# A graph transformer layer with experts on one core: zero stores spread over the projection, two buffers for left-over tiles, first weights loaded elsewhere

### Which function is being tuned?

```python
xn = layernorm(x)
# graph attention: softmax over the edges of each destination
k, q, v = heads(xn @ Wk.T + bk) @ rel_att, heads(xn @ Wq.T + bq), heads(xn @ Wv.T + bv) @ rel_msg
score = sum(q[dst] * k[src], -1) * rel_pri / sqrt(dk)
attn  = segment_softmax(score, dst)
agg   = segment_sum(v[src] * attn, dst)
x = x + (agg @ Wa.T + ba) * alpha + xn * (1 - alpha) + mix(xn)   # mix: linear attention without softmax
# experts
xf = layernorm(x)
top_w, top_i = top_k(xf @ Wg + bg, 2);  w = scatter(softmax(top_w), top_i)
out = x + sum_e w[:, e] * (gelu(xf @ W1[e] + b1[e]) @ W2[e] + b2[e])
```

### What was edited?

The transfer that zeroed all of `out` at the start becomes one store of 256 rows in each of the 25 projection pairs, issued by ScalarE. Tags and `half` of the left-over tiles get two buffers, and `half` of the next tile is computed ahead of the wait for this tile's output buffers. The weights of the first two experts of the left-over tiles are loaded once the attention's key and value buffers are no longer read, ahead of the turns without attention; for that the buffers are laid out anew, so that these weights lie over the key and value buffers.

```diff
+        kv = [sb(att, f"kv{k}", [P, SLOTS, KVW]) for k in range(UNROLL)]
         acc = sb(att, "acc", [P, NT, SW])
         m_tab = sb(att, "m_tab", [P, NT, H])
-        kv = [sb(att, f"kv{k}", [P, SLOTS, KVW]) for k in range(UNROLL)]
...
-        w1 = sb(root, "w1", [P, NE, HALVES, HID])
-        w2 = sb(root, "w2", [P, NE, HC, D])
-        b2b = sb(root, "b2b", [P, NE, D])
...
-        tag = sb(xp, "tag", [P, 2, TAGS])
-        half = sb(xp, "half", [P, 2, D])
+        half = sb(xp, "half", [P, 2, 2 * D])
+        tag = sb(xp, "tag", [P, 2, 2 * TAGS])
...
+        w_all = sb(xp, "w_all", [P, NE, 2, HALVES * HID])
+        w1 = w_all[:, :, 0, :].rearrange("p e (c n) -> p e c n", c=HALVES)
+        w2 = w_all[:, :, 1, :].rearrange("p e (c n) -> p e c n", c=HC)
+        b2b = sb(xp, "b2b", [P, NE, D])
...
# SyncE
             tiles = sp.value_load(ti[0:1, 3, 0:1], min_val=NE, max_val=MOST)
-            sp.sem_inc(S["tag_free"], 1)
+            sp.sem_inc(S["tag_free"], 2)
...
# GpSimd, ahead of the first addition to out
-            pool.wait_ge(S["zone_out"], 32)
+            pool.wait_ge(S["blank_out"], 16 * (NT // 2))
+            pool.wait_ge(S["zone_out"], 16)
...
# ScalarE
-            act.wait_ge(S["ffn_const"], 5)
-            act.dma_start(out.rearrange("(t p) f -> p t f", p=P), bcast(zrows[:, 0:D].unsqueeze(1), [P, NT, D]))\
-                .then_inc(S["zone_out"], 16)
             act.wait_ge(S["small_in"], 16 * 33)
...
                         ac(hss[:, b, :], hss[:, b, :], ACT.Sqrt, bias=zero_col, scale=1.0 / (DK - 1)).then_inc(S["hstd_ready"], 1)
+                    act.dma_start(out[bass.ds(2 * P * i, 2 * P), :].rearrange("(b p) f -> p b f", p=P),
+                                  bcast(zrows[:, 0:D].unsqueeze(1), [P, 2, D])).then_inc(S["blank_out"], 16)
...
+            act.wait_ge(S["kv_done"], 1)
+            load_weights(0)
+            load_weights(1)
             total = act.value_load(counts[0:1, 2:3], min_val=1, max_val=TURNS)
             with act.Fori(passes, total) as j:
...
-            load_weights(0)
             act.dma_start(b2b[:, :, :], a["L0_ffn_b2"].partition_broadcast(P)).then_inc(b2_in, 16)
-            load_weights(1)
...
# VectorE
             weigh(k1, 1).then_inc(S["vb_ready"], 1)
+            dve.wait_ge(S["vb_ready"], last + UNROLL)
+            dve.sem_inc(S["kv_done"], 1)
...
+            def halve(f, t2, h2):
+                dve.wait_ge(S["tag_in"], 16 * f + 16)
+                dve.wait_ge(S["xs_in"], 16 * f + 16)
+                for b in pairs:
+                    ins = ts(h2[:, b, :], xs[:, b, :], t2[:, b, 6:7], t2[:, b, 5:6], ALU.mult, ALU.add)
+                ins.then_inc(S["xs_half"], 1)
+
+            halve(0, tag[:, 0, :].rearrange("p (b f) -> p b f", b=2), half[:, 0, :].rearrange("p (b f) -> p b f", b=2))
             dve.wait_ge(b2_in, 16)
...
                     lg_ = chain(dve, S["dve_tag"], f, 2)
-                    dve.wait_ge(S["tag_in"], 16 * f + 16)
+                    halve(f + 1, tags(f + 1), halves(f + 1))
+                    now, part = tags(f), halves(f)
                     dve.wait_ge(S["y_free"], f + 1)
                     for b in pairs:
-                        v.tensor_copy(slot_tok[b][:, :], tag[:, b, 0:1])
...
-                    dve.wait_ge(S["xs_in"], 16 * f + 16)
-                    for b in pairs:
-                        ts(half[:, b, :], xs[:, b, :], tag[:, b, 6:7], tag[:, b, 5:6], ALU.mult, ALU.add).then_inc(S["dve_half"], 1)
-                    dve.wait_ge(S["dve_half"], 2 * f + 2)
-                    dve.sem_inc(S["xs_half"], 1)
                     dve.sem_inc(S["tag_free"], 1)
...
+                    dve.wait_ge(S["y_ready"], 2 * f + 2)
```

More of the change, by code:

```diff
@@ L356, in build @@
             kv_ready msk_ready va_ready vb_ready half_summed summed tile_q o_idx o_winin o_kvidx o_gath o_sready o_pready
-            o_vready o_sum o_qfree o_qin over_done zone_out first_ready
+            o_vready o_sum o_qfree o_qin over_done zone_out blank_out first_ready
             fx_in agg_ready agt_ps agt_sb res_ps var2 std2 shift_ready x3_ready x3_ps x3_sb gate_ps gate_d
@@ L361, in build @@
             left tab_ready zero_out xs_in xs_free xs_ps xs_sb h_ps h_sb y_ps y_used y_ready y_free added xs_half
-            tag_in tag_free dve_tag dve_half """.split()
+            tag_in tag_free kv_done dve_tag """.split()
         S = {n: sem(n) for n in names}
@@ L520, in _ @@
             load_tile(1)
-            sp.wait_ge(S["zone_out"], 32)
+            sp.wait_ge(S["zone_out"], 16)
             sp.wait_ge(S["sel_ready"], 1)
@@ L590, in load_tags @@
                 sp.wait_ge(S["tag_free"], f + 1)
-                sp.dma_start(tag[:, :, :], xsd[bass.ds(tile_row(f), TOK), D:XW].rearrange("(b p) f -> p b f", p=P))\
+                sp.dma_start(tag[:, bass.ds(f % 2, 1), :].rearrange("p a (b f) -> p (a b) f", b=2),
+                             xsd[bass.ds(tile_row(f), TOK), D:XW].rearrange("(b p) f -> p b f", p=P))\
                     .then_inc(S["tag_in"], 16)
             tiles = sp.value_load(ti[0:1, 3, 0:1], min_val=NE, max_val=MOST)
-            sp.sem_inc(S["tag_free"], 1)
+            sp.sem_inc(S["tag_free"], 2)
             load_rows(0)
-            load_tags(0)
+            sp.dma_start(tag[:, 0, :].rearrange("p (b f) -> p b f", b=2),
+                         xsd[bass.ds(tile_row(0), TOK), D:XW].rearrange("(b p) f -> p b f", p=P)).then_inc(S["tag_in"], 16)
             load_rows(1)
@@ L1026, in project @@
                             .then_inc(S["xn_kept"], 1)
+            act.wait_ge(S["ffn_const"], 5)
             project(0, AT_RING, 0)
@@ L1137, in _, with load_weights @@
                     slots[k](i)
+            def load_weights(e):
+                for w, name in ((w1, "L0_ffn_W1"), (w2, "L0_ffn_W2")):
+                    act.dma_start(w[:, e], a[name][e].rearrange("(c p) n -> p c n", p=P)).then_inc(w_of[e % 2], 16)
+            act.wait_ge(S["kv_done"], 1)
+            load_weights(0)
+            load_weights(1)
             total = act.value_load(counts[0:1, 2:3], min_val=1, max_val=TURNS)
@@ L1152, in _ @@
             act.sem_inc(S["h_sb"], 4)
-            def load_weights(e):
-                for w, name in ((w1, "L0_ffn_W1"), (w2, "L0_ffn_W2")):
-                    act.dma_start(w[:, e], a[name][e].rearrange("(c p) n -> p c n", p=P)).then_inc(w_of[e % 2], 16)
-            load_weights(0)
             act.dma_start(b2b[:, :, :], a["L0_ffn_b2"].partition_broadcast(P)).then_inc(b2_in, 16)
-            load_weights(1)
             def turned_rows(f):
@@ L1745, in _, with tags, halves @@
             dve.sem_inc(S["xs_half"], 1)
+            def tags(f):
+                return tag[:, bass.ds(f % 2, 1), :].rearrange("p a (b f) -> p (a b) f", b=2)
+            def halves(f):
+                return half[:, bass.ds(f % 2, 1), :].rearrange("p a (b f) -> p (a b) f", b=2)
+            def halve(f, t2, h2):
[5 more added lines that the diff above has]
+            halve(0, tag[:, 0, :].rearrange("p (b f) -> p b f", b=2), half[:, 0, :].rearrange("p (b f) -> p b f", b=2))
             dve.wait_ge(b2_in, 16)
@@ L1752, in _ @@
                     lg_ = chain(dve, S["dve_tag"], f, 2)
-                    dve.wait_ge(S["tag_in"], 16 * f + 16)
+                    halve(f + 1, tags(f + 1), halves(f + 1))
+                    now, part = tags(f), halves(f)
                     dve.wait_ge(S["y_free"], f + 1)
                     for b in pairs:
-                        v.tensor_copy(slot_tok[b][:, :], tag[:, b, 0:1])
-                    lg_(stt(mine[:, :, 0:2], tag[:, :, 1:3], float(e), tag[:, :, 3:5], ALU.is_equal, ALU.mult))
+                        v.tensor_copy(slot_tok[b][:, :], now[:, b, 0:1])
+                    lg_(stt(mine[:, :, 0:2], now[:, :, 1:3], float(e), now[:, :, 3:5], ALU.is_equal, ALU.mult))
                     lg_(tt(mine[:, :, 2:3], mine[:, :, 0:1], mine[:, :, 1:2], ALU.add))
-                    dve.wait_ge(S["xs_in"], 16 * f + 16)
-                    for b in pairs:
-                        ts(half[:, b, :], xs[:, b, :], tag[:, b, 6:7], tag[:, b, 5:6], ALU.mult, ALU.add).then_inc(S["dve_half"], 1)
-                    dve.wait_ge(S["dve_half"], 2 * f + 2)
-                    dve.sem_inc(S["xs_half"], 1)
                     dve.sem_inc(S["tag_free"], 1)
@@ L1768, in _ @@
                         dve.wait_ge(S["y_used"], 2 * f + b + 3)
-                        stt(yst[:, b, :], yst[:, b, :], mine[:, b, 2:3], half[:, b, :], ALU.mult, ALU.add).then_inc(S["y_ready"], 1)
-            dve.sem_inc(S["xs_half"], 1)
+                        stt(yst[:, b, :], yst[:, b, :], mine[:, b, 2:3], part[:, b, :], ALU.mult, ALU.add).then_inc(S["y_ready"], 1)
+                    dve.wait_ge(S["y_ready"], 2 * f + 2)
 def kernel(**inputs):
```

### What did one profiled run look like?

One profiled execution on the slowest core, in us unless ns is written; L12 is line 12 of the kernel. 1 busy time (PEld: TensorE's weight loads), 2 busy tenths in 40 slices (PEclk: granted clock), 3 DMA queues, 4 the chain that ended last, 5 costly groups with the idle time before them and its releaser, 6 DMA issues.

```text
span 3547.2 us, 54159 instructions
## 1 busy us (share of the span) xinstructions
PE 2641.0 (74%) x10954; PEld 2064.3 (58%) x10955; DVE 2584.6 (73%) x6083; ACT 1234.5 (35%) x2995; POOL 2340.5 (66%) x2284
## 2 busy tenths in 40 slices
PE   3536627888888887877877877888877787877676
PEld 2324416666666666666666666666666666666565
DVE  3656658888888888888888888888888888863111
ACT  1212113444443344433434333343433344443111
POOL 6557327777777777777777777777777777741111
PEclk9868868989989999999999999998999999898888
DMA  9255527777777777777777777777777777745532
GB/s 150 89 46 189 180 77 232 231 239 242 245 246 238 238 223 224 231 242 238 217 231 215 239 229 243 218 236 220 232 239 231 239 212 224 219 129 136 155 75 48
DMA packets 390182, 708.63 MB, mean 200 GB/s; under 512 B 95110, under 2 KB 245314, under 8 KB 390026
## 3 DMA queue, kind: packets, MB, share of 16 engines
q0 software_dynamic: 173952, 468.04, 45.6%
q1 hardware_dynamic: 198058, 214.83, 19.3%
q10 hardware_dynamic: 18144, 25.46, 2.4%
HBM read 687.70 MB, written 75.12 MB: 215 GB/s over the span
## 4 chain that ended last, share of the span: by engine, by line
POOL 29%; issue 28%; DMA 15%; DVE 11%; PE 6%; DVEq 3%; POOLq 1%; SPq 0%; ACT 0%; ACTq 0%
POOL kv L391 23%; DMA kv<-kv_table,idx 8%; DMA out<-yst,slot_tok 2%; POOL out L400 2%; POOL routed_rows L396 2%; PE ps_y L997 2%; DMA routed_rows<-xrow,rowi 2%; DVEq L1506 1%; POOL sorted_nodes L396 1%; DVE prod L1467 1%; PE ps_sum L853 1%; DMA out<-ryst,rtok 1%; DVE wv L1492 1%; DMA xs<-routed_rows 1%; PE ps_out L889 1%
## 5 line engine op out<-in xcount | busy, mean ns | idle before, releaser
L391 POOL DMA_INDIRECT kv<-kv_table,idx x1760 | 1763.7, 1002 | 536.9 <-issue 514.9
L853 PE MATMUL ps_sum<-wv,ident 128*128 128x264 f32 x3536 | 1011.4, 448 | 491.6 <-DVE wv L1492 491.6
L853 PEld LDWEIGHTS ps_sum<-wv,ident 128*128 128x128 f32 x3536 | 770.1, 223 | 717.5 <-DVE wv L1492 563.1
L1467 DVE TENSOR_TENSOR prod<-kv,q_ps 128x2048 f32<-128x2048 f32 x220 | 502.4, 2284 | 311.5 <-DMA kv<-kv_table,idx 299.0
L1492 DVE TENSOR_TENSOR wv<-kv,soft_ps 128x1056 f32<-128x1056 f32 x442 | 550.1, 1245 | 0.0
L1471 DVE TENSOR_REDUCE ex<-prod 128x64 f32<-128x2048 f32 x220 | 501.9, 2281 | 14.9 <-DVE rmine L1585 13.0
L889 PE MATMUL ps_out<-rw,rhid 128*128 128x256 f32 x1904 | 462.1, 398 | 0.0
L882 PE MATMUL ps_hid<-rxst,rw 128*128 128x256 f32 x1888 | 426.9, 379 | 0.0
L889 PEld LDWEIGHTS ps_out<-rw,rhid 128*128 128x128 f32 x1904 | 365.5, 197 | 88.8 <-issue 39.9
L882 PEld LDWEIGHTS ps_hid<-rxst,rw 128*128 128x128 f32 x1888 | 354.1, 190 | 45.7
L1036 ACT COPY m_tab<-nmax 128x8 f32 x220 | 43.4, 197 | 768.7 <-DVE corr L1486 760.3
(11 more groups left out here) (369 smaller groups left out, 3527.7 us busy)
## 6 DMA issues: line engine op xcount, KB each, us to landing
rw<-L_ffn_W SPq DMA_DIRECT2D x120, 1024.0 KB, 7.8
qst<-sorted_rows SPq DMA_DIRECT2D x222, 128.0 KB
kv<-kv_table,idx POOLq DMA_INDIRECT x1760
w<-L_ffn_W ACTq DMA_DIRECT2D x16, 1024.0 KB, 7.6
fx<-sorted_rows SPq DMA_DIRECT2D x60, 256.0 KB
rxs<-routed_rows SPq DMA_DIRECT2D x60, 256.0 KB, 4.1
kv_table<-kvst SPq DMA_DIRECT2D x50, 256.0 KB, 2.1
out<-zrows ACTq DMA_DIRECT2D x1, 6400.0 KB, 53.0
```

Source lines behind the costliest of these rows:

```text
L391: pool.indirect_dma_start(out=dst_ap, out_offset=None, in_=table, in_offset=bass.IndirectOffsetOnAxis(ap=idx_ap, axis=0), bounds_check=bou ...
L853: ins = mm(ps_sum[k % 2][:, 0:SW], ident[:, :], wv[:, s * SW:(s + 1) * SW], start=(s == 0), stop=(s == SLOTS - 1))
L1467: return tt(prod[:, :].rearrange("p (s f) -> p s f", s=SLOTS), kv[k][:, :, 0:D], bcast(q, [P, SLOTS, D]), ALU.mult)
```

### What were the times without the change?

| | |
|---|---|
| median of three runs | 3545.43 us (3542.72 to 3546.49) |
| the profiled execution | 3549.18 us, span in the trace 3547.2 us |
| TensorE busy | 2641.0 us, 74% of the span |
| VectorE busy | 2584.6 us, 73% |
| GpSimd busy | 2340.5 us, 65% |
| ScalarE busy | 1234.5 us, 35% |
| granted TensorE clock | 0.893 of full speed, mean |
| `out` zeroed in one transfer | 6400 KB, 53.0 us from issue to landing |

### Faster or slower?

The kernel now needs 2.6% less time.

The changed kernel took 3451.69 us (median; 3447.63 to 3453.02), the kernel before 3544.07 us beside it: a ratio of 0.974, with a 95% interval of 0.9723 to 0.9757, or 92.4 us less. The profiled execution has a span of 3445.7 us, 101.5 us less than that of before. That is more than the 92.4 us between the medians: the profiled execution before (3549.18 us) was slower than its median, and the one after (3447.63 us) was the fastest of its four. TensorE's busy time fell by 38 us, that of VectorE, ScalarE and GpSimd moved by less than 4 us each; the rest of what went is idle time.

The account below looks back on a forecast made before the run. It took the left-over tiles' loop of additions, `half` and fetch as the largest part, with TensorE the bound afterwards; 65 + 10 - 2 + 9 = 82 us gained, so 3463 us, range 3440 to 3490.

Parts of the forecast that it names:

- The loop of additions, `half` and fetch: Left-over tiles: the chain through additions, `half` (0.74 us) and row fetch (2.85 us) makes 21.7 us a tile.
- TensorE then sets the period: Left-over tiles: with the fetch out of the loop, TensorE sets about 15.2 us a tile; gain 10 x 6.5 = 65 us.
- The additions take 11 to 12 us and leave room: Left-over tiles: two additions of 3.8 us with issue and handovers take 11 to 12, below TensorE's 15 to 16.
- 10 us less ahead of the first tile: Before the first left-over tile: with 4 MB of weights fetched earlier, 10 us less until the first products.
- 2 lost in the last routed turns: Last routed tiles: the early weight fetch may cost them 2 us.
- The start 15 us earlier: Start: small inputs no longer queue beside 6.4 MB of zeros, so fold and first projections come 15 us earlier.
- 6 given back: Projection: 25 zero stores share the queues with projection and gathers, costing 6 us; net 9 at the start.
- The way to slower: Projection: each zero store delays its pair about 2.7 us, 68 us in all; about 3603 us, chance of slower 0.03.

### Why was the prediction right, and which of its steps were off?

The forecast was 3463 us with a range of 3440 to 3490, and faster; 3451.69 us were measured. The main cause of the 92.4 us is the loop over the left-over tiles: the fetch of a tile's rows no longer stands behind the two additions into `out` of the tile before, and the period fell from 21.7 to 14.2 us a tile. With that part of the change alone the kernel was 77.9 us faster, with the zero stores alone 8.5, with the early weights alone 5.7, together 92.1.

- **The loop of additions, `half` and fetch set the old period of 21.7 us.** Right. With only `half` moved ahead of the wait for the additions, and no second buffer, the kernel was 72.4 us faster. The forecast named the second buffers as the means. They are one of two: with them and `half` left behind the wait, the time was 3453.1 us, that of the whole change. What matters is that the fetch of a tile's rows no longer follows the additions of the tile before; being one tile ahead or being ahead of the wait each suffice.
- **TensorE then sets the period, at about 15.2 us, a gain of 65 us.** The bound was right, the size 1 us a tile off: 14.26 us, and 77.9 us gained. This is the term of the sum that missed most; the 1 us a tile makes 9 of its 13 us, and the rest is of the size by which executions differ (the trace of that run began the attention 4.4 us earlier than before, with no edit in the code ahead of it). The 15 to 16 us were made of products and transposes of before, measured while TensorE had just waited 5 us for rows: 7 to 8 us of second products, up to 1.1 of transposes, granted clock 0.86 on the mean. That TensorE would idle less and keep its clock was said, but not put into the sum. Without gaps the clock was 1.00, the second products 6.91 and the transposes 0.44; TensorE's busy time over the tiles fell from 182.5 to 158.9 us for the same 748 instructions. The Trainium skill says on the page "TensorE: Matmul & The Clock Gate", in Part 1 on the clock gate, that the throttled clock is the default and activity releases it; the rows agree: 0.86 with waits in each tile, 1.00 without.
- **The additions take 11 to 12 us and leave room.** Right for a tile whose additions are undisturbed, too short on the mean. With three quarters of the second products left out the period fell to 13.3 us, not to 11 or 12. Undisturbed tiles took 11.5 to 11.7 us, but seven of 21 additions took 4.9 to 8.0 us in place of 3.8. Six of the seven started within 3.5 us of the issue of 2 MB of weights for a further expert; that these loads are the cause was not tested.
- **10 us less ahead of the first tile, 2 lost in the last routed turns.** Mis-sized: 5.7 us in place of 8. The first fetch of rows lost its contention (6.97 to 2.74 us with the early weights alone), and no loss shows in the turns (103.6 us for 103.9). But the zeroing of the padding was credited with too much. It took 10.44 us before and still 8.9 with the weights gone; the 6.6 us in the trace of the whole change stand alone, as two more kernels with the early weights took 8.6 and 8.8.
- **The start 15 us earlier, 6 given back because the 25 zero stores share the queues with projection and gathers, net 9.** The net was right partly by luck, as the reason for the give-back was wrong. The small inputs came 18.5 us earlier, the attention began 11 to 13 us earlier, and the zero stores alone brought 8.5 us. The Trainium skill says on the page "DMA: Bandwidth & Descriptors", under "Queues, rings and completion order", that each DMA engine takes turns between the queues that have work for it; the traces agree in that the small inputs on SyncE's queue were held up by the zeros on ScalarE's: ScalarE's wait for them was 42.1 us beside the 6.4 MB, and 27.3 without. What gives the time back is a wait that was hidden before: VectorE compares rows that GpSimd gathers from about 16 us on, and these gathers hardly move with the zeros: the last of them starts at 80.0 us, at 81.2 before. Before, VectorE came to them late and did not wait; in the changed kernel it waited 6.54 us, and started 84.54 us into the kernel in place of 97.97. That is 13.4 us earlier, and the attention then began 13.3 us earlier, with 22 of the zero stores issued in between. So these stores cost next to nothing there; with the zero stores alone it is 12.5 and 11.2 us, so at most some 1 us.
- **The way to slower: each zero store delays its pair of node tiles by its own transfer, 68 us in all.** It did not occur: with the zero stores alone the kernel was 8.5 us faster.

The forecast gain was 82 us. It was 13 us too small in the tiles, 2 too large ahead of them and about right at the start, so the errors offset each other only in part, and the forecast time was 11 us too long.

### What carries over to other kernels?

Where a single buffer is refilled only after a small operation has read it, look at what that operation stands behind in its engine's order: here 0.74 us of work behind a wait for two additions put a fetch into the loop, and moving it, without a byte of memory, brought 72 of the 78 us that it brought together with second buffers. Size the loop that is left with durations of a stretch in which that engine did not wait, since those of before hold a lower clock, here 0.86 for 1.00. And before the next step, measure the second loop: with three quarters of the second products left out the period was 13.3 us, not the 11.65 of its undisturbed tiles, so speeding up TensorE further would win about 1 us a tile. Where something at the start comes earlier, look for the next wait that does not move with it: here the inputs came 18.5 us earlier, and 13.4 us were left behind a wait for gathers that had long been under way.

### What did the runs show that was not expected?

An indirect addition of 128 rows into `out` took 3.6 to 3.9 us in the kernel before, and up to 8.0 us in the kernel with fewer products. Zeroing 2 MB of padding rows in eight stores took 6.6 to 10.4 us from the last issue on. With 4 MB of weights no longer loaded beside it, and nothing else changed, it took 8.9 us for 10.4, but it took 9.0 as well with the weights still there and the zeros of `out` spread over the projection; so how much the weights cost it is open. Of the time that the tiles gained, some 24 us are TensorE's shorter busy time for the same 748 matmul instructions, at a granted clock of 0.96 for 0.86 over the whole of them. The kernel before spread from 3535.7 to 3554.2 us over all its runs, so the two smaller parts of the change, 5.7 and 8.5 us, show only in the medians.
